# Second softmax's probabilities turned two graphs at a time, its products by graph in two row groups, waits of the turned rows at the products ahead of them

### What does this kernel compute?

```python
x = x + gnn(layernorm(x), adj, ...)   # masked attention per graph, 12 heads of 32, keys are the 64 nodes
x = x + ffn(layernorm(x), ...)
# ffn, per graph: normed = ln(h); score = sigmoid(normed @ Wr + br)
#   the 10 nodes with the lowest score (idx) are chosen
#   chosen nodes:  attn = softmax(q k^T / sqrt(32)) v @ Wo + bo, queries are the chosen nodes alone
#   other nodes:   mix  = (normed + score * pooled) @ Wm + bm
#   h = h + merged;  out = h + gelu(ln(h) @ W1 + bf1) @ W2 + bf2
```

### What does the change do?

Four things change. (1) The probabilities of a tile's two graphs stand side by side in `p2` (120 x 128) and are turned by one transpose: 4 instead of 8 per group. `p2z` and its clearing are gone, the scaling is one VectorE operation on 512 columns instead of two on 256, and the turned rows are taken out by one copy and one subtraction of 480 columns instead of two of each. (2) The products with the values go by graph: 64 rows and 40 columns, the two graphs of a tile in turn, each in its own 64 rows of the array and its own bank of PSUM, 72 matmuls instead of 36. (3) `turn_pair` has no wait and no carrier. Its waits, and that of the turned probabilities, stand ahead of an earlier product: the last piece of the second feed-forward product, the last matmul of `mix(3)`, the last two of the next group's `keys(0)`. (4) The turning of `n2`'s first pair moves ahead of the last matmul of `keys(0)`.

```diff
-        p2z = space_g[0:SROWS, :, :].rearrange("p a (b k) -> p (a b) k", k=P)
...
         def cx_head(i):
-            return psum[HD * i:HD * i + HD, CX_BANK:CX_BANK + KC, 0:GB * HQ * TOPK].rearrange(
-                "p c (b k) -> p c b k", k=HQ * TOPK)[:, :, :, TOPK * i:TOPK * i + TOPK]
+            return psum[HD * i:HD * i + HD, CX_BANK:CX_BANK + 2, 0:KC * TILES * HQ * TOPK].rearrange(
+                "p b (c k) -> p c b k", k=HQ * TOPK)[:, :, :, TOPK * i:TOPK * i + TOPK]
...
-                pl.wait_ge(s["z_set"], count(g, 1, 1))
-                rest(1)
-                pl.memset(space_g[0:SROWS, :, :], 0.0).then_inc(s["p2z_clear"], 1)
...
-                for i in range(2):
-                    act.copy(p2T[0].rearrange("p (h b) r -> p h (b r)", h=2)[:, i, :], bank(PT2_BANK + i, width=half_bank))\
-                       .then_inc(s["p2T_hi"], 1)
+                turned2 = bank(PT2_BANK, width=TILES * SROWS).rearrange("p (t r) -> p t r", r=SROWS)
+                act.copy(p2T[0], turned2).then_inc(s["p2T_hi"], 1)
...
-                dve.wait_ge(s["p2z_clear"], count(g, 1, 1))
-                for b in range(2):
...
-                last.then_inc(s["p2_set"], 1)
+                dve.tensor_tensor(p2, p2, rden2[:, :].unsqueeze(2).to_broadcast([SROWS, GB, NODES]), ALU.mult)\
+                   .then_inc(s["p2_set"], 1)
...
-                for i in range(2):
-                    dve.wait_ge(s["p2T_hi"], count(g, 2, i + 1))
...
+                dve.wait_ge(s["p2T_hi"], count(g, 1, 1))
+                turned2 = bank(PT2_BANK, width=TILES * SROWS).rearrange("p (t r) -> p t r", r=SROWS)
+                dve.tensor_tensor(p2T[1], turned2, p2T[0], ALU.subtract).then_inc(s["p2T_lo"], 1)
...
-            def product(o, lhs, rhs, terms, before_term=None):
+            def product(o, lhs, rhs, terms, ahead_of={}):
...
                     for a, b in ((0, 0), (0, 1), (1, 0)):
+                        if n in ahead_of:
+                            ahead_of[n]()
                         last = pe.matmul(o, lhs(k, a), rhs(k, b), start=(n == 0), stop=(n == total_ - 1))
...
-            def turn_pair(src, t, o, ready, g, signal):
-                pe.wait_ge(ready, count(g, TILES, t + 2))
-                if not isinstance(g, int):
-                    pe.matmul(psum[:, o[0], 0:2], ident_h[:, :], ident_h[:, 0:2], start=True, stop=True)
+            def turn_pair(src, t, o, signal):
...
-            def front_turns(g):
+            def front_ready(g):
+                pe.wait_ge(s["y_ready"], count(g, TILES, TILES))
+                if not (isinstance(g, int) and g == 0):
+                    pe.wait_ge(s["mix_read"], count(g - 1, TILES, 3))
+            def front_turns():
...
-                for b in range(GB):
-                    o = psum[:, PT2_BANK + b // (GB // 2), (b % (GB // 2)) * SROWS:(b % (GB // 2) + 1) * SROWS]
-                    last = pe.transpose(o, p2z[:, b, :], const[0:SROWS, C_ID:C_ID + SROWS])
+                def p2_ready():
+                    pe.wait_ge(s["YT_set"], count(g, 1, 1))
+                    pe.wait_ge(s["p2_set"], count(g, 1, 1))
+                fill(FILL[10], p2_ready)
+                for t in range(TILES):
+                    pair = p2[:, 2 * t:2 * t + 2, :].rearrange("p b n -> p (b n)")
+                    last = pe.transpose(psum[:, PT2_BANK, t * SROWS:(t + 1) * SROWS], pair,
+                                        const[0:SROWS, C_ID:C_ID + SROWS])
...
-                        o = psum[:, CX_BANK + c, 2 * t * HQ * TOPK:2 * (t + 1) * HQ * TOPK]
+                        col = (c * TILES + t) * HQ * TOPK
                         for n, (i, j) in enumerate(((0, 0), (0, 1), (1, 0))):
-                            last = pe.matmul(o, v2[i][:, t, c * P:(c + 1) * P],
-                                             p2T[j][:, 2 * t:2 * t + 2, c * HQ * TOPK:(c + 1) * HQ * TOPK],
-                                             start=(n == 0), stop=(n == 2))
+                            for b in range(2):
+                                own = slice(b * NODES, (b + 1) * NODES)
+                                last = pe.matmul(psum[:, CX_BANK + b, col:col + HQ * TOPK],
+                                                 v2[i][own, t, c * P:(c + 1) * P],
+                                                 p2T[j][own, t, c * HQ * TOPK:(c + 1) * HQ * TOPK],
+                                                 start=(n == 0), stop=(n == 2))
...
-                mix(3)
+                mix(3, {3 * KC - 1: lambda: front_ready(g + 1)} if more else {})
...
+                def n2_ready(t):
+                    if more:
+                        pe.wait_ge(s["v_lo"], count(g + 1, TILES, 2 if t == 0 else 3))
+                    pe.wait_ge(s["n2_ready"], count(g, TILES, t + 2))
...
+                def between():
+                    turn_n2(0)
+                    n2_ready(2)
                 if more:
                     front_values(g + 1)
-                    keys(g + 1, 0)
-                fill(FILL[17])
-                for t in range(0, TILES, 2):
-                    if more:
-                        pe.wait_ge(s["v_lo"], count(g + 1, TILES, 2 if t == 0 else 3))
-                    turn_pair(n2, t, T3_BANKS[t // 2], s["n2_ready"], g, s["t3_ps"])
+                    keys(g + 1, 0, {3 * KC - 2: lambda: n2_ready(0), 3 * KC - 1: between})
...
+                turn_n2(2)
```

More of the change, by code:

```diff
@@ L174, in gnn_ffn_kernel @@
         p2 = space_n[0:SROWS, 0:GB * NODES].rearrange("p (b n) -> p b n", n=NODES)
-        p2z = space_g[0:SROWS, :, :].rearrange("p a (b k) -> p (a b) k", k=P)
-        p2T = [space_n[:, GB * NODES + h * GB * SROWS // 2:GB * NODES + (h + 1) * GB * SROWS // 2].bitcast(F16)
-               .rearrange("p (b r) -> p b r", r=SROWS) for h in range(2)]
+        p2T = [space_n[:, GB * NODES + h * TILES * SROWS // 2:GB * NODES + (h + 1) * TILES * SROWS // 2].bitcast(F16)
+               .rearrange("p (t r) -> p t r", r=SROWS) for h in range(2)]
         ctxT = [sb(f"ctxT_{h}", [P, KC * SELN], F16) for h in ("hi", "lo")]
@@ L244, in ctx_head @@
         def ctx_head(buf, i):
-            return buf[HD * i:HD * i + HD, :].rearrange("p (c b q) -> p c b q", c=KC, q=TOPK)
+            return buf[HD * i:HD * i + HD, :].rearrange("p (c b q) -> p c b q", b=2, q=TOPK)
         half_h = HC // 2
@@ L274, in gnn_ffn_kernel @@
             x_in adj_in_ stats1 norm1 y_ready t1_ps yT_hi yT_lo k_ps k_hi k_lo v_ps v_hi v_lo vB_in0 vB_in1 vB_in2 vB_in3
-            q_ps q_hi q_lo mask0_set ones_set xbv_set qB_clear p2z_clear adj_used s_ps s_read p_shift p_exp
+            q_ps q_hi q_lo mask0_set ones_set xbv_set qB_clear adj_used s_ps s_read p_shift p_exp
             pt_ps pt_hi pt_lo pv_ps att_ready
@@ L799, in both @@
                 act.wait_ge(s["pt2_ps"], count(g, 1, 1))
-                half_bank = GB // 2 * SROWS
-                for i in range(2):
-                    act.copy(p2T[0].rearrange("p (h b) r -> p h (b r)", h=2)[:, i, :], bank(PT2_BANK + i, width=half_bank))\
-                       .then_inc(s["p2T_hi"], 1)
+                turned2 = bank(PT2_BANK, width=TILES * SROWS).rearrange("p (t r) -> p t r", r=SROWS)
+                act.copy(p2T[0], turned2).then_inc(s["p2T_hi"], 1)
                 act.wait_ge(s["cx_ps"], count(g, 1, 1))
@@ L1216, in both @@
                 also(2)
-                half_bank = GB // 2 * SROWS
-                for i in range(2):
-                    dve.wait_ge(s["p2T_hi"], count(g, 2, i + 1))
-                    p2v = [p2T[h].rearrange("p (h b) r -> p h (b r)", h=2)[:, i, :] for h in range(2)]
-                    last = dve.tensor_tensor(p2v[1], bank(PT2_BANK + i, width=half_bank), p2v[0], ALU.subtract)
-                last.then_inc(s["p2T_lo"], 1)
+                dve.wait_ge(s["p2T_hi"], count(g, 1, 1))
+                turned2 = bank(PT2_BANK, width=TILES * SROWS).rearrange("p (t r) -> p t r", r=SROWS)
+                dve.tensor_tensor(p2T[1], turned2, p2T[0], ALU.subtract).then_inc(s["p2T_lo"], 1)
                 if more:
@@ L1294, in _ @@
         def _(pe):
-            def product(o, lhs, rhs, terms, before_term=None):
+            def product(o, lhs, rhs, terms, ahead_of={}):
                 n, total_ = 0, 3 * len(terms)
                 for k in terms:
-                    if before_term is not None:
-                        before_term(k)
                     for a, b in ((0, 0), (0, 1), (1, 0)):
+                        if n in ahead_of:
+                            ahead_of[n]()
                         last = pe.matmul(o, lhs(k, a), rhs(k, b), start=(n == 0), stop=(n == total_ - 1))
@@ L1354, in feed1, with feed2 @@
                         lambda c, h: n2T[h][:, c], range(KC)).then_inc(s["f1_ps"], 1)
-            def feed2(f, t, part):
+            def feed2(f, t, part, ahead_of_last=None):
                 if part == 0:
@@ L1367, in feed2 @@
                     for a, b in ((0, 0), (0, 1), (1, 0)):
```

(62 more changed lines are left out.)

### Where does the old version spend its time?

One profiled execution on the slowest core, in us unless ns is written; L12 is line 12 of the kernel. 1 busy time (PEld: TensorE's weight loads), 2 busy tenths in 40 slices (PEclk: granted clock), 3 DMA queues, 4 the chain that ended last, 5 costly groups with the idle time before them and its releaser, 6 DMA issues.

```text
span 1780.3 us, 47520 instructions
## 1 busy us (share of the span) xinstructions
PE 1731.7 (97%) x18873; PEld 1015.2 (57%) x18873; DVE 1180.8 (66%) x3383; ACT 818.6 (46%) x1489; POOL 729.1 (41%) x992
## 2 busy tenths in 40 slices
PE   6789999999999999999999999999999999999989
PEld 3554655656565565655656465565656556565554
DVE  6876766767666675766767676675766767576651
ACT  4544445444454444445444454544445444444531
POOL 3234434444343443434343444443434353443422
PEclk9879999999999999999999999999999999999989
DMA  5210110001111000111100111000111100111000
GB/s 176 79 41 20 31 30 27 25 11 35 26 31 30 27 15 21 31 30 31 27 8 32 25 31 30 27 19 17 35 26 31 29 27 10 25 31 28 6 14 18
DMA packets 70798, 54.05 MB, mean 30 GB/s; under 512 B 47419, under 2 KB 70549, under 8 KB 70549
## 3 DMA queue, kind: packets, MB, share of 16 engines
q1 hardware_dynamic: 70548, 50.60, 10.3%
HBM read 25.01 MB, written 12.58 MB: 21 GB/s over the span
## 4 chain that ended last, share of the span: by engine, by line
PE 92%; DVE 3%; POOL 2%; issue 1%; ACT 1%; DMA 0%; POOLq 0%; SPq 0%; DVEq 0%; ACTq 0%
PE psum L1302 52%; PE psum L1368 19%; PE psum L1616 5%; PE psum L1479 3%; PE psum L1605 2%; PE psum L1384 2%; PE psum L1506 2%; PE psum L1490 1%; PE psum L1310 1%; PE psum L1658 1%; PE psum L1631 1%; POOL x L570 1%; PE psum L1577 1%; PE psum L1649 1%; PE psum L1339 1%
## 5 line engine op out<-in xcount | busy, mean ns | idle before, releaser
L516 POOL TENSOR_TENSOR hT_lo<-space_g,hT_hi 128x512 f16<-128x512 f32 x192 | 221.9, 1156 | 358.4 <-DVE hT_hi L851 358.4
L1302 PE MATMUL psum<-space_n,w_hi 128*128 128x512 f16 x1152 | 345.2, 381 | 2.3 <-DVE space_n L946 1.6
L650 ACT ACTIVATE space_g<-psum,vecs 128x512 f32<-128x512 f32 x192 | 131.9, 687 | 274.2 <-PE psum L1302 273.9
L508 POOL TENSOR_TENSOR rstd<-ve,minus_half 128x1 f32<-128x1 f32 (+1 forms) x192 | 116.3, 606 | 332.8 <-DVE neg_mean L928 330.4
L1368 PE MATMUL psum<-w_hi,hT_hi 128*128 128x384 f16 x768 | 251.0, 327 | 0.0
L1368 PE MATMUL psum<-w_hi,hT_lo 128*128 128x384 f16 x768 | 250.3, 326 | 0.0
L1368 PE MATMUL psum<-w_lo,hT_hi 128*128 128x384 f16 x768 | 250.3, 326 | 0.0
L1302 PE MATMUL psum<-space_n,w_lo 128*128 128x512 f16 x576 | 219.3, 381 | 0.0
L851 DVE CAST hT_hi<-space_g 128x512 f16<-128x512 f32 x192 | 83.0, 432 | 172.5 <-ACT space_g L650 172.5
L1302 PEld LDWEIGHTS psum<-space_n,w_hi 128*128 128x128 f16 x1152 | 107.5, 98 | 129.3 <-issue 6.8
L1302 PE MATMUL psum<-w_v_hi,space_t_hi 128*128 128x384 f16 (+1 forms) x384 | 127.1, 331 | 2.6 <-DVE space_t_lo L946 2.1
(11 more groups left out here) (257 smaller groups left out, 3989.9 us busy)
## 6 DMA issues: line engine op xcount, KB each, us to landing
vB<-space_v SPq DMA_DIRECT2D x256, 49.5 KB, 2.2
xin<-x_dram SPq DMA_DIRECT2D x16, 768.0 KB, 4.9
out_dram<-resid SPq DMA_DIRECT2D x64, 192.0 KB, 1.9
hT_hi<-L_ffn_W_dram SPq DMA_DIRECT2D x4, 576.0 KB, 4.0
adj_in<-adj_dram SPq DMA_DIRECT2D x16, 128.0 KB, 4.7
hT_lo<-L_ffn_W_dram SPq DMA_DIRECT2D x3, 576.0 KB, 4.6
hT_hi<-L_gnn_Wv_dram SPq DMA_DIRECT2D x1, 576.0 KB, 5.8
hT_hi<-L_gnn_Wk_dram SPq DMA_DIRECT2D x1, 576.0 KB, 6.9
```

What stands on the lines that cost most here:

```text
L508: steps.done(pl.tensor_tensor(rstd[:, t, :], ve[:, t, :], minus_half[:, 0:n], ALU.pow))
L516: pl.tensor_tensor(hT[1][:, m, :], gel[m % 2][:, :], hT[0][:, m, :], ALU.subtract)\
L650: act.activation(gel[m % 2], bank(6 + m % 2), ACT.Gelu, bias=bf1[:, m:m + 1])\
L1302: last = pe.matmul(o, lhs(k, a), rhs(k, b), start=(n == 0), stop=(n == total_ - 1))
```

### What were the times without the change?

| what | value |
|---|---|
| median of 3 runs | 1781.99 us (1781.6 to 1785.94) |
| profiled execution, its own time | 1782.09 us |
| its span | 1780.3 us, granted TensorE clock 0.987 |
| TensorE (PE) busy | 1731.7 us, 97% |
| VectorE (DVE), ScalarE (ACT), GpSimd (POOL) busy | 66%, 46%, 41% |
| chain that ended last | PE 92%, DVE 3%, POOL 2% |

### What was predicted before the run?

The prediction took TensorE, busy for 97% of the span, to bound the kernel where the change acts. Its terms, 6.6 + 5.6 + 1 - 3, gave about 10 us less: 1772 us, range 1763 to 1780.

### Faster or slower?

The edit cost 2.2% of the run time.

The changed kernel takes 1823.07 us (median of 4 runs, 1818.75 to 1827.26) beside 1782.55 us for the kernel before: a ratio of 1.0219, with an interval of 1.0203 to 1.0236. It is slower by some 40 us where 10 us less were forecast. The profiled execution took 1820.82 us, its span is 1819.0 us, its mean granted clock 0.978 (before: 0.987).

A forecast was written before the change was run, and what follows sets the result against it.

The forecast's parts named there:

- GpSimd's dropped clearing of `p2z`: GpSimd's clearing of a buffer, removed by the change; claimed to be off the path, with no term in the sum.
- the half-row products with the values: TensorE's 72 products replacing 36; estimated at 20.5 ns each, 1.48 us against 1.29 us, 3 us more over 16 groups.
- the strongest way to a slower kernel: Products with the values stepping at 39 ns: 1.5 us more in each of 16 groups, 24 us in all, near 1793 us.
- The transposes of the probabilities: On TensorE, four instead of eight per group: 0.41 us instead of 0.82 us, about 6.6 us less over 16 groups.
- The carriers: Each holds TensorE 0.10 us ahead of transposes; dropping four in each of 14 loop groups was to save 5.6 us.
- the first softmax's half-row transposes: TensorE transposes with a wait and no carrier, read as starting without a gap; so moved waits were expected to cost nothing.
- The first group's exposed wait: A 2.1 us wait in the first group, to shrink by about 1 us through the halved copy and subtraction.
- the forecast sum of 10 us: Total saving over the kernel: 6.6 + 5.6 + 1 - 3, about 10 us less; faster by over 0.3% had chance 0.73.

### Why was the prediction wrong?

The main cause of the outcome: the dropped clearing of `p2z` took with it GpSimd's wait for VectorE's `Z`. This wait had kept GpSimd's four additions of the bias `bf2` out of the time in which VectorE makes its four diag products (the scores times an identity, which TensorE then broadcasts). Without it they run side by side. Three of the four diag products take 1.03 us instead of 0.25 us, and TensorE waits 1.93 us for them in each of 15 groups (29.0 us). Behind ten of these waits its clock falls to half for a stretch (about 17 us more). With GpSimd's wait alone put back the changed kernel took 1775.3 us, 0.5 per cent less than the kernel before. With only the additions moved ahead in the kernel before, that one took 1829.31 us, 2.5 per cent more.

Point by point:

- The forecast put GpSimd's dropped clearing of `p2z` off the path, at no cost. This is the step that failed. The clearing itself was off the path, 0.95 us on an engine that is busy for 41% of the span. Its wait was not: GpSimd's 9.42 us of idle time ahead of it were what kept two engines apart. The forecast asked what the removed work cost, and not what the freed engine would do with its time, and beside whom. The path that made the kernel slower was not among those that it named.
- That an addition of GpSimd holds up a VectorE instruction is seen in the timeline: the additions take 1.00 us each with and without company, while the four diag products together take 3.12 us instead of 0.74 us. The first product of a group, which starts 0.16 us ahead of the first addition, keeps its 0.25 us. The Trainium skill, "SBUF — State Buffer", section "Who interferes with whom", says that VectorE and GpSimd share one pair of ports, that a `tensor_scalar` in a two-port mode needs it, and that whoever starts first holds the pair for the whole instruction; the trace agrees, with 1.03 us for a product of 0.25 us behind additions of 1.00 us. No run here tried another form of the diag product, so the port as such is the reading of the Trainium skill; what the runs show is that the overlap is the cause.
- The forecast had no term for the clock. With TensorE's idle stretch filled by matmuls that do no useful work, the changed kernel fell from 1823.07 to 1808.4 us, with the diag products as slow as without them. So about 15 us of the loss is the clock's.
- The forecast estimated the half-row products with the values at 20.5 ns each, and named 39 ns as the strongest way to a slower kernel. They step at 14 ns (72 in 1.00 us). Even with the 0.10 us ahead of them this part is 0.19 us shorter per group than before, 1.10 us instead of 1.29 us, where 0.19 us more was forecast.
- The transposes of the probabilities went from 0.82 us to 0.41 us per group, as forecast.
- The carriers, small matmuls ahead of the half-row transposes, were put at 0.10 us each, 5.6 us in all. They cost nothing in the total: with the carriers and the old places of the waits put back, beside GpSimd's wait, the kernel took 1774.39 us, against 1775.3 us without them. The forecast rested on the reading that the first softmax's half-row transposes, which have no carrier, start without a gap. This reading was wrong: in the trace of the kernel before they start at 919.73, 0.26 us behind the start of the last full-row matmul at 919.47, where the pitch is 0.16 us. A part of these 0.10 us returns as a gap ahead of the half-row transposes, and where a carrier is really saved, the next step waits for other engines. The Trainium skill, "TensorEngine Tiling (Array Packing)", section "Key Properties", says that a change of the tiling mode drains the engine; the gap of 0.10 us at each change from full to half rows agrees.
- The first group's exposed wait did not shrink by 1 us: the waits for the scaled and for the turned probabilities there are 3.2 + 2.4 us, and were 3.5 + 2.1 us: 5.6 us both times.

What is left of the change with GpSimd's wait in place, about 9 us (0.52 per cent), is close to the forecast sum of 10 us, but by other terms: 16 x (0.41 + 0.19) = 9.6 us from the transposes and the products, and nothing from the carriers. That the sums agree is luck: the carriers' 5.6 us and the 1 us of the first group did not come, and the products gave 3 us where 3 us were to be lost.

### What carries over to other kernels?

A wait that goes away with the work it guarded may have ordered something else: list what stands behind it on its engine, see in the timeline when that will now run, and what the other engines do at that time. Here it was GpSimd and VectorE, where an addition of 1.00 us held up a product of 0.25 us for about its whole length. And an idle stretch of TensorE may cost more than its length: here waits of 29.0 us cost about 17 us more by the slower clock behind them.

### What was not expected of the hardware?

- Behind a wait of 1.93 us the clock was granted at 0.51 for 3.4 us, when TensorE was already at work again. This came in ten of 15 groups, and in seven of 15 of the kernel before with only the additions moved, whose waits are as long; what decides between the groups is not shown. With the wait at 0.47 us it came in none, and the mean granted clock was 0.988.
- Products of 64 rows in two row groups, with 40 columns each, step at 14 ns, while 80 columns on the full array take 36 ns: one pair takes 28 ns and does the work of one full product.
- The half-row transposes start 0.10 us late whether a carrier stands ahead of them or not.
